# A graph network on one core: standardizing by ScalarE as scale and offset, kept transposed x feeds the node layer, two matrices made one

## The diff under test

In both stages ScalarE does the standardizing, as Identity activations with a scale (the power) and an offset that VectorE computes for a whole chunk (`centre`, minus mean times power); in the hidden stage this is done in place in `x_nm`. Only the very last standardizing stays with VectorE. Buffers of moments go from 2 to 5 sets. The transposed x is copied out of PSUM once, into `xT`, which gets a row of ones and feeds the node layer as well as, much later, the first update layer. The hidden rows get two buffers, and the last chunk is handled in two parts. The second message layer and the aggregate's part of the first update layer are multiplied into one matrix `w_both` during the second count pass; x's part of the first update layer for chunk 0 no longer waits for the end of the edge stage. Affine steps of the last chunk move from GpSimd to VectorE, and the buffers of the update stage (PSUM, `updT`, the sum with x) become two of each.

```diff
-        xT = within(at4, NP)[0:D, :]
+        xT = within(at4, NP)[0:DA, :]
...
+        hid_rows = [hid_nm, hid[:, RING - 1, 0:C, 0:D2]]
...
-        stage_x = stage[0:DA, :].rearrange("f (c n) -> f c n", c=C)
-        t3 = stage[:, 0:C * D].rearrange("p (c f) -> p c f", c=C)
-        updT = okey_all[0:DA, 0:2 * CN].bitcast(F32)
+        updT = [okey_all[0:DA, 0:2 * CN].bitcast(F32), stage[0:DA, :]]
...
+        centre = sb("centre", [P, 5, C])
...
+        w_msg2T = sb("w_msg2T", [D, DA])
+        w_both = sb("w_both", [DA, D])
...
+        PARTS = [(c, 0, C) for c in range(NC - 1)] + [(NC - 1, 0, HALF), (NC - 1, HALF, C)]
...
-            for c in range(NC):
-                sp.wait_ge(node2.copied, c + 1)
-                sp.dma_start(hidden_rows[:, c * C:(c + 1) * C, :], hid_nm[:, :, :]).then_inc(node2.stored, 16)
+            for n, (c, a, b) in enumerate(PARTS):
+                sp.wait_ge(node2.copied, n + 1)
+                sp.dma_start(hidden_rows[:, c * C + a:c * C + b, :], hid_rows[c % 2][:, a:b, :]).then_inc(node2.stored[c % 2], 16)
...
-            for n, one in enumerate((stage_x[D:DA, :, :], updT[D:DA, :], hid[:, :, :, D2:D2 + 1])):
-                if n:
-                    pool.wait_ge(s_bias_rows, n)
+            for c in range(NC):
+                if c:
+                    pool.wait_ge(node2.rstd, c)
+                nc.gpsimd.memset(xT[D:DA, c * CN:(c + 1) * CN], 1.0).then_inc(s_bias_rows, 1)
+                pool.wait_ge(s_bias_rows, c + 1)
+                if c >= 2:
+
+                    pool.wait_ge(node2.normed, c - 1)
+                power(c % 2, c, node2.var, node2.rstd)
+            pool.wait_ge(node2.rstd, NC)
+            for n, one in enumerate((hid[:, :, :, D2:D2 + 1], updT[0][D:DA, :], updT[1][D:DA, :])):
+                pool.wait_ge(s_bias_rows, NC + n)
                 nc.gpsimd.memset(one, 1.0).then_inc(s_bias_rows, 1)
-            for c in range(NC):
-                power(node2, 0, c)
-            pool.wait_ge(node2.stored, 16 * NC)
+            for k in range(2):
+                pool.wait_ge(node2.stored[k], 16 * sum(c % 2 == k for c, a, b in PARTS))
...
-            power(node3, 0, 0)
-            affine(0)
-            for c in range(NC - 1):
-                power(node3, 0, c + 1)
-                power(node3, 1, c)
-                affine(c + 1)
-            power(node3, 1, NC - 1)
+
+            def outer_power(c):
+                if c >= 3:
+                    pool.wait_ge(node3.out_done, c - 2)
+                power(2 + c % 3, c, node3.outer_var, node3.outer_rstd)
+
+            for c in range(NC):
+                if c >= 2:
+                    pool.wait_ge(node3.normed, c - 1)
+                power(c % 2, c, node3.var, node3.rstd)
+                if c >= 1:
+                    affine(c - 1)
+                if c >= 2:
+                    outer_power(c - 2)
+            outer_power(NC - 2)
+            outer_power(NC - 1)
...
+                if isinstance(c, int) and c == NCC - 4:
+                    pe.wait_ge(s_weights, 176)
+                    nc.tensor.transpose(psum[0:D, 0, 0:DA], w_msg2_sb[:, :], ident[0:DA, 0:DA]).then_inc(s_both, 1)
+                if isinstance(c, int) and c == NCC - 2:
+                    pe.wait_ge(s_both_kept, 1)
+                    nc.tensor.matmul(psum[0:DA, 1, 0:D], w_msg2T[:, :], w_upd1a_sb[:, :], start=True, stop=True)\
...
             pe.wait_ge(count2.done, 1)
-            pe.wait_ge(s_bias_rows, 3)
...
-                for j in range(C):
-                    mm = nc.tensor.transpose(turned_x[0:D, j, :], t2[:, j, :], ident[:, :])
+                for j in range(a, b):
+                    mm = nc.tensor.transpose(turned_x[0:D, j, :], x_nm[:, c * C + j, :], ident[:, :])
...
                     pe.wait_ge(node2.copied, c)
-                for j in range(C):
-                    mm = nc.tensor.matmul(hid_ps[:, j, :], stage_x[:, j, :], w_node_sb[:, :], start=True, stop=True)
+                for j in range(a, b):
+                    at = (c * C + j) * P
+                    mm = nc.tensor.matmul(hid_ps[:, j, :], xT[:, at:at + P], w_node_sb[:, :], start=True, stop=True)
                 mm.then_inc(node2.product, 1)
...
-            for c in range(NC):
-                turn_x(c)
+            for n, (c, a, b) in enumerate(PARTS):
+                turn_x(n, c, a, b)
                 if c + 2 < NC:
                     turn_sums(c + 2)
-                hidden_chunk(c)
+                hidden_part(n, c, a, b)
...
+            def update_ps(c, q):
+                return psum[0:D, (0 if c % 2 else 2) + q, 0:CN // 2]
+
+            def first_update_layer(c):
+                if c >= 2:
+                    pe.wait_ge(node3.hidden, c - 1)
                 for q in range(2):
                     at = c * CN + q * (CN // 2)
-                    mm = nc.tensor.matmul(psum[0:D, q, 0:CN // 2], w_msg2_sb[:, :], acc[:, at:at + CN // 2],
-                                          start=True, stop=True)
-                mm.then_inc(node3.turned, 1)
-
-            def first_update_layer(c):
-
-                if c:
-                    pe.wait_ge(node3.hidden, c)
+                    nc.tensor.matmul(update_ps(c, q), w_upd1x_sb[:, :], xT[0:D, at:at + CN // 2], start=True, stop=False)
+                if c == 0:
+                    pe.wait_ge(pass3.done, 1)
                 for q in range(2):
                     at = c * CN + q * (CN // 2)
-                    nc.tensor.matmul(psum[0:D, 2 + q, 0:CN // 2], w_upd1x_sb[:, :], xT[:, at:at + CN // 2],
-                                     start=True, stop=False)
-                pe.wait_ge(node3.x_staged, c + 1)
-                for q in range(2):
-                    mm = nc.tensor.matmul(psum[0:D, 2 + q, 0:CN // 2], w_upd1a_sb[:, :],
-                                          aggT[:, q * (CN // 2):(q + 1) * (CN // 2)], start=False, stop=True)
-                mm.then_inc(node3.x_turned, 1)
+                    mm = nc.tensor.matmul(update_ps(c, q), w_both[:, :], acc[:, at:at + CN // 2], start=False, stop=True)
+                mm.then_inc(node3.x_added, 1)
...
+
+            pe.wait_ge(pre_added, 2 * NG)
+            first_update_layer(0)
             for c in range(NC):
-                first_update_layer(c)
                 if c + 1 < NC:
-                    second_message_layer(c + 1)
+                    first_update_layer(c + 1)
                 second_update_layer(c)
...
-            def copy_hidden(c):
-                act.wait_ge(node2.x_turned, c + 1)
-                nc.scalar.copy(stage_x[0:D, :, :], turned_x[0:D, :, :]).then_inc(node2.x_staged, 1)
-
-                nc.scalar.copy(xT[:, c * CN:(c + 1) * CN],
-                               psum[0:D, 2:4, :].rearrange("p b n -> p (b n)")[:, 0:CN]).then_inc(node2.x_kept, 1)
-                act.wait_ge(node2.product, c + 1)
-                if c:
-                    act.wait_ge(node2.stored, 16 * c)
-                nc.scalar.copy(hid_nm[:, :, :], hid_ps).then_inc(node2.copied, 1)
+            act.wait_ge(s_both, 1)
+            nc.scalar.copy(w_msg2T[:, :], psum[0:D, 0, 0:DA]).then_inc(s_both_kept, 1)
+            act.wait_ge(s_both, 2)
+            nc.scalar.copy(w_both[:, :], psum[0:DA, 1, 0:D]).then_inc(s_both_kept, 1)
+
+            def norm_x(n, c, a, b):
+                act.wait_ge(node2.scaled, c + 1)
+                for j in range(a, b):
+                    x_tile = x_nm[:, c * C + j, :]
+                    last = nc.scalar.activation(x_tile, x_tile, ACT.Identity, bias=centre[:, c % 2, j:j + 1],
+                                                scale=rstd[:, c % 2, j:j + 1])
+                last.then_inc(node2.normed, 1)
+
+            def keep_x(n, c, a, b):
+                act.wait_ge(node2.x_turned, n + 1)
+                nc.scalar.copy(xT[0:D, c * CN + a * P:c * CN + b * P],
+                               psum[0:D, 2:4, :].rearrange("p b n -> p (b n)")[:, a * P:b * P]).then_inc(node2.x_kept, 1)
+
+            def copy_hidden(n, c, a, b):
+                act.wait_ge(node2.product, n + 1)
+                if c >= 2:
+                    act.wait_ge(node2.stored[c % 2], 16 * (c // 2))
+                nc.scalar.copy(hid_rows[c % 2][:, a:b, :], hid_ps[:, a:b, :]).then_inc(node2.copied, 1)
 
             act.wait_ge(count2.done, 1)
-            for c in range(NC):
-                copy_hidden(c)
+            for n, part in enumerate(PARTS):
+                norm_x(n, *part)
+                if n:
+                    copy_hidden(n - 1, *PARTS[n - 1])
+                keep_x(n, *part)
+            copy_hidden(len(PARTS) - 1, *PARTS[-1])
...
             def update_gelu(c):
-                act.wait_ge(node3.x_turned, c + 1)
-                if c:
-                    act.wait_ge(node3.product, c)
-                nc.scalar.activation(updT[0:D, :].rearrange("f (q n) -> f q n", q=2), psum[0:D, 2:4, 0:CN // 2],
...
+                act.wait_ge(node3.x_added, c + 1)
+                if c >= 2:
```

(183 more changed lines are left out.)

65 lines of the change are left out of this document (17 added, 48 removed).

## The program it belongs to

```python
_o = jnp.argsort(dst, stable=True)
src = src[_o]; dst = dst[_o]
...
neigh1 = mean_agg(h); neigh2 = mean_agg(neigh1)      # mean over the incoming edges
x = _layernorm(x + L * neigh1 + (1.0 - L) * neigh2)  # L = 0.5
...
edge_input = jnp.concatenate([x[src], edge_attr], axis=-1)
messages = _gelu(edge_input @ mW1 + mb1) @ mW2 + mb2
gates = jax.nn.sigmoid(_gelu(edge_input @ gW1 + gb1) @ gW2 + gb2)
aggregated = jax.ops.segment_sum(messages * gates, dst, num_segments=x.shape[0])
combined = jnp.concatenate([x, aggregated], axis=-1)
update = _gelu(combined @ uW1 + ub1) @ uW2 + ub2
h = x + update
x = _layernorm(x + layernorm_with_gain_and_offset(h))   # eps 1e-05 in both
```

## The kernel as it stood

| | |
|---|---|
| median of 3 executions | 3305.85 us (3305.09 to 3313.89) |
| profiled execution: its time, its span | 3305.23 us, 3303.4 us |
| mean granted TensorE clock | 0.833 |
| busy: TensorE, VectorE, ScalarE, GpSimd | 74%, 63%, 25%, 67% |
| hidden stage, VectorE, one chunk | mix 0.86 and 0.86 us, moments 1.22, 0.58 and 0.17 us, standardize 1.77 us, copy into x 0.51 us |
| hidden stage, VectorE, last chunk | its standardize starts at 1218.66 us; the copy after it ends at 1220.97 us |
| first edge group | VectorE adds its edge part at 1245.89 us |
| update stage, VectorE, one chunk | add 0.86 us, moments 1.22, 0.58 and 0.53 us, standardize 1.76 us; moments 1.22, 0.58 and 0.17 us, standardize 1.75 us |
| update stage, VectorE, last operation | starts at 3293.91 us, 1.77 us long |
| ScalarE | GELU of 128x768 841 ns; tanh of 128x8 0.30 us |

### One profiled run, no edit

The page is one execution under the profiler, slowest core; times in us unless marked ns, Lnnn a source line. Parts: engine busy times, 40 slices in busy tenths (PEclk is TensorE's granted clock), DMA queues, the critical chain, the costliest instruction groups (busy, mean ns, idle before and its releaser), DMA issues. The chain is left out here.

```text
span 3303.4 us, 64113 instructions
## 1 busy us (share of the span) xinstructions
PE 2432.7 (74%) x15525; PEld 2062.9 (62%) x15526; DVE 2072.9 (63%) x4709; ACT 832.0 (25%) x1142; POOL 2196.8 (67%) x2202
## 2 busy tenths in 40 slices
PE   6999999998999965666666666666666666666655
PEld 4777777776877755555555565555555665556653
DVE  9999999985333364555555555555555555555557
ACT  5555555541000021121212121211221121212121
POOL 0757556405777627777777777777777777777755
PEclk9999999998999977777777777777777777777777
DMA  6544444417887613333333333333333333333321
GB/s 160 176 170 171 156 172 161 158 59 244 283 286 275 240 62 94 94 96 94 95 94 95 94 95 94 95 95 95 94 94 95 94 95 94 95 94 96 94 66 30
DMA packets 215428, 416.57 MB, mean 126 GB/s; under 512 B 81203, under 2 KB 167196, under 8 KB 202062
## 3 DMA queue, kind: packets, MB, share of 16 engines
q0 software_dynamic: 103104, 198.02, 23.1%
q1 hardware_dynamic: 107950, 216.27, 18.9%
q10 hardware_dynamic: 4320, 1.65, 0.2%
HBM read 317.63 MB, written 98.11 MB: 126 GB/s over the span
## 5 line engine op out<-in xcount | busy, mean ns | idle before, releaser
L727 POOL DMA_INDIRECT room<-hidden_table,idx x1572 | 1487.0, 946 | 494.0 <-issue 493.1
L1030 PE MATMUL psum<-w_edge_sb,ea_sb 128*128 128x192 f32 x3232 | 920.1, 465 | 479.0 <-DVE room L1807 477.6
L1030 PEld LDWEIGHTS psum<-w_edge_sb,ea_sb 128*128 128x128 f32 x3232 | 850.4, 288 | 503.2 <-DVE room L1807 488.4
L828 PE MATMUL psum<-x,room 128*128 128x291 bf16 (+1 forms) x5488 | 765.7, 288 | 10.4 <-DVE x L1581 6.0
L687 POOL DMA_INDIRECT room<-x_table,row_index x480 | 535.1, 1115 | 328.6 <-issue 142.8
L1176 ACT ACTIVATE room<-room 128x768 f32<-128x768 f32 x404 | 335.9, 841 | 1397.3 <-DVE room L1807 1152.4
L828 PEld LDWEIGHTS psum<-x,room 128*128 128x128 f16 x5488 | 535.4, 98 | 168.4 <-DVE x L1581 7.3
L1807 DVE TENSOR_TENSOR room<-room,psum 128x768 f32<-128x768 f32 (+1 forms) x404 | 359.3, 931 | 408.1 <-DMA room<-hidden_table,idx 395.0
L1011 PE MATMUL psum<-ol,room 128*97 128x64 f32 x3224 | 336.7, 261 | 259.2 <-DVE ol L1828 259.2
L1011 PEld LDWEIGHTS psum<-ol,room 128*97 128x97 f32 x3224 | 312.6, 175 | 325.5 <-issue 280.2
L1138 ACT CAST room<-psum 128x784 f16<-128x784 f32 x448 | 362.1, 812 | 323.1 <-PE psum L821 322.2
(11 more groups left out here) (208 smaller groups left out, 1242.2 us busy)
## 6 DMA issues: line engine op xcount, KB each, us to landing
counts<-room SPq DMA_DIRECT2D x52, 1568.0 KB, 5.4
room<-counts SPq DMA_DIRECT2D x52, 1568.0 KB
key<-hidden_table SPq DMA_DIRECT2D x3000, 0.8 KB
key<-hidden_table ACTq DMA_DIRECT2D x2120, 0.8 KB
ea_sb<-in_ea SPq DMA_DIRECT2D x202, 128.0 KB, 2.4
room<-hidden_table,idx POOLq DMA_INDIRECT x1572
room<-x_table,row_index POOLq DMA_INDIRECT x480
hidden_table<-room SPq DMA_DIRECT2D x7, 672.0 KB, 3.5
```

The costliest lines, as they stand in the source:

```text
L727: pool.indirect_dma_start(hid[:, k, t, 0:D2], None, hidden_table, bass.IndirectOffsetOnAxis(ap=idx[:, k, t:t + 1].bitcast(U32), axis=0),). ...
L828: mm = nc.tensor.matmul(psum[0:CW, bank, 0:3 * width], slab[:, t * CW:(t + 1) * CW], x3[:, t, :, 0:width], start=(t == 0), stop=(t == NT - 1))
L1030: mm = nc.tensor.matmul(pre_ps[h][:, t, :], ea_sb[:, k, h * P:h * P + P], w_edge_sb[:, t, :], start=True, stop=True)
```

## Timing with the edit

The edit hardly moved the run time (-0.44%).

The changed kernel takes 3291.24 us (median of 6, 3289.49 to 3294.58) against 3305.47 us for the kernel before, measured alongside (median of 6): a ratio of 0.9956, 95% interval 0.9945 to 0.9967. The profiled execution has a span of 3287.8 us against 3303.4. Faster, but by 14 us where 34 were forecast, and outside the forecast range of 3260 to 3288 us.

The account below looks back on a forecast made before the run. VectorE was taken to bound both changed stages, the limit then passing to ScalarE with TensorE and to GpSimd. Some 11 us from the hidden stage and 23 from the update stage make 34: 3272 us, range 3260 to 3288.

Parts of the forecast that it names:

- the six periods of the hidden stage: Hidden stage: VectorE needs some 4.2 us, the period falls from 6.21 to 5.0 us a chunk, six periods give 7 us.
- the drain of the update stage: End of the update stage: last chunk's affine on VectorE and a shorter drain bring 5 us.
- The mechanism: Update stage: without two standardizings of 1.76 us VectorE needs about 6 us; GpSimd becomes the limit at about 7.0.
- the 14 forecast: Update stage: chunks 9.06 us apart fall to about 7.0; 7 chunks give 14 us.
- ScalarE with TensorE: Hidden stage's next limit after VectorE: seven scaled activations, two copies and waits for TensorE, estimated at 5.0 us a chunk.
- The edge stage: After the hidden stage: the gathers and all edge groups move up by some 11 us.
- The two small terms of the hidden stage: Hidden stage: first transposes no longer waiting for GpSimd's fills, 2 us, and the shorter tail, 2 us more.
- The first transposes without GpSimd's fills: Start of the hidden stage: the first transposes no longer wait for GpSimd's fills, 2 us.
- The shorter tail: End of the hidden stage: a shorter tail brings 2 us.
- The start of the update stage: Update stage: one matrix less with its copy, and x's share multiplied early, shorten the start by 4 us.
- about 0.3 us each: Scaled activation on ScalarE: about 0.3 us; at 0.7 us instead, the strongest way to slower, the kernel ends at 3325 us.

## Looking back

### Why the prediction was right in direction and wrong in size

The kernel was forecast to get 34 us faster, to 3272 us (range 3260 to 3288); it got 14 us faster, to 3291.24. Between the profiled executions 18.4 us of the 34 are missing: 9.6 in the six periods of the hidden stage, 5.6 in the drain of the update stage, 3.0 at its start, the rest in small differences.

**The main cause of what was gained: two standardizings of a chunk left a full VectorE in the update stage.** Six periods there take 37.0 us where they took 50.3, 13.3 us of the 15.6 by which the profiled execution got shorter (3287.8 us against 3303.4). Before, VectorE was busy for 33.9 of 36.1 us in the middle of the stage. When VectorE was given these two steps back and all else of the change was kept, the six periods took 53.3 us and the kernel 3307.32 us, 1.0003 times the kernel before. The mechanism was forecast rightly, down to the engine that becomes the next limit: GpSimd is busy for 29.1 of 32.2 us in the middle of the stage, beside a VectorE that is full as well. That the 13.3 us come so near the 14 forecast is in part luck: the forecast took seven periods of 9.06 us falling to 7.0, while there are six, which averaged 8.4 us before and 6.2 after.

**Where the expected gain of the hidden stage went: into a new wait.** The prediction added up the work of each engine and let the limit pass from VectorE to "ScalarE with TensorE", at 5.0 us a chunk, so that six periods would save 7 us. This is the step that failed: they took 40.3 us where they had taken 37.7, 2.6 us more. ScalarE's own work was close to the estimate (2.61, 1.28 and 0.90 us a chunk, 4.8 together), but before a standardizing it waited 1.7 to 2.2 us for its offset, in five of the six periods. The offset of a chunk stands in VectorE's program behind the mix of the next chunk; the mix needs sums that TensorE turns only after the transposes that wait for ScalarE. Before the change VectorE took the moments of the next chunk (L1670) while TensorE transposed (L984) and turned sums (L974), and its next mix (L1695) followed without a wait:

```profile
1189.28 0.97 PE L984 MATMUL psum<-ident,t 128*96 128x128 f32 x7 [0.60 <-DVE t L1683]
...
1189.87 1.22 DVE L1670 BATCH_NORM_STATS2 bn<-x_nm 128x6 f32<-128x96 f32 x7
...
1190.08 0.74 PE L974 MATMUL psum<-ident,acc 96*128 96x96 f32 x7
...
1191.88 0.85 DVE L1695 TENSOR_TENSOR t<-psum,inv_deg 128x672 f32<-128x672 f32 x1
```

It waited for turned sums for only 5.2 us in the whole stage; now the moments come while ScalarE standardizes, and VectorE waits 17.9 us. So the waits close to a lap through ScalarE, TensorE and VectorE: standardizing, transposes, turning of sums, mix, offset, and the next standardizing. The lap takes 6.2 us where the transposes take 0.97 us (granted clock 0.85 over the lap) and 7.5 us where they take 1.70 us (0.67; in one such lap TensorE was busy for 7.25 of 7.5 us, and the product of the chunk before held the transposes back by 0.4 us); the average of 6.7 us is above the 6.3 before. The clock alone does not explain it: by an estimate from these rows, six laps of 6.23 us would be 37.4 us, as long as the 37.7 before. With only the order on TensorE exchanged, so that the sums are turned first, the steady period fell to 4.88 us, the estimate's size, at a granted clock of 1.00, and the stage from 73.59 to 68.39 us; with the standardizing given back to VectorE the period was 5.87 us in the steady part; with the product on TensorE cut to half its width it was still up to 7.54 us. So the loss is the order of waits, not the load of ScalarE or the product. The edge stage was forecast to begin some 11 us earlier; its first addition came 3.2 us earlier.

**The two small terms of the hidden stage held, one of them with help.** The first transposes without GpSimd's fills were put at 2 us and brought 2.1; before the change TensorE waited 3.88 us there until GpSimd's fills had ended. The shorter tail was put at 2 us and brought 3.1; in part that is clock, as the last chunk's product took 4.85 us before (granted clock 0.50) and 1.57 and 1.24 us in its two parts after (1.00), and no run separates the two.

**The start of the update stage was forecast 4 us shorter and is 1.0 shorter.** The forecast rested on one matrix less, and on x's share of the first update layer being multiplied early, before the edge stage has ended. In TensorE's program that share stands behind the last window product of the edge stage, so it is early only by the wait for the last addition into `acc`. Timeline of TensorE after:

```profile
3212.53 1.54 PE L1051 MATMUL psum<-ol,room 128*97 128x64 f32 x8 [2.00 <-DVE ol L1889]
3213.86 3.25 PE L1093 MATMUL psum<-room,w_upd1x_sb 96*96 96x448 f32 x4
3216.90 2.25 PE L1098 MATMUL psum<-acc,w_both 97*96 97x448 f32 x4
3218.99 1.67 PE L1093 MATMUL psum<-room,w_upd1x_sb 96*96 96x448 f32 x4
3220.50 1.67 PE L1098 MATMUL psum<-acc,w_both 97*96 97x448 f32 x4
3222.00 1.70 PE L1107 MATMUL psum<-w_upd_sb,okey 97*128 97x96 f32 x14
```

The share began at 3213.86 us, 0.35 us before the last addition into `acc`, so nearly all of it lay on the path. The first GELU did begin 2.55 us sooner after that addition (4.98 us against 7.53 before the change), but the second layer of chunk 0 (the last line) queued behind the whole first layer of chunk 1, which took 1.5 us of this back.

**The drain was forecast 5 us shorter and is 0.6 us longer.** The prediction counted a saving for the last chunk's affine steps on VectorE and a shorter drain; it did not follow the last chunks through the queues. The chain of waits after, in order of time (start, length, who):

```profile
3263.92 1.49 POOL rstd L722
3265.41 1.58 POOL room L764
...
3267.12 1.60 POOL room L764
3268.72 1.46 POOL rstd L722
...
3270.28 1.22 DVE bn L1737 x7
...
3272.38 0.77 DVE room L1944
...
3273.17 0.87 DVE room L1945
...
3274.49 1.23 DVE bn L1737 x7
...
3276.70 0.47 ACT room L1305
...
3277.52 1.80 ACT room L1305 x5
...
3279.34 0.33 DVE room L1753
```

GpSimd, full through the stage, reaches the outer power of chunk 4 only at 3268.72 us, behind the affine steps of chunk 5. VectorE waits 3.1 us for it, then runs moments of chunk 5, the moved affine and moments of chunk 6 in one row, and at last waits 2.7 us more for ScalarE, which standardizes chunk 5 only after them. Outer results now trail the inner ones by three chunks where it was one, so more is left to drain. This reading rests on the traces alone; no run took the drain apart.

### What to carry to other kernels

Work per engine tells the period of a pipeline only if no lap of waits is longer: before moving a step to another engine, write down its operands' way back, engine by engine and in the order of each program, and add up the lap. Where such a lap binds, an exchange of two steps in the program of a third engine can bring more than taking work off the engine that looked full: here the exchange took 5.2 us off the hidden stage, while giving the standardizing back to VectorE changed that stage by 0.9 us. Count start and drain by the same walk: an early product is early only as far as its place in the engine's program.

### What the runs showed of the hardware

A VectorE operation on SBUF alone can stand still for as long as a GpSimd operation runs. The timeline after shows a small operation, 128x7:

```profile
3237.60 0.17 DVE L1743 TENSOR_SCALAR var_eps<-mean_var 128x7 f32<-128x7 f32 x1
...
3239.38 1.60 POOL L764 TENSOR_TENSOR room<-room,ln_gb_sb 128x672 f32<-128x672 f32 x1
3239.61 1.40 DVE L1743 TENSOR_SCALAR var_eps<-mean_var 128x7 f32<-128x7 f32 x1
```

It took 0.17 us in one place and 1.40 us in another, where it ended at 3241.01 us, with the GpSimd operation (3240.98 us); this happened for five of fourteen, 1.02 to 1.40 us each. When VectorE standardized in the update stage, one row of seven took 4.34 us in place of 1.76. Not every operation is held: batch-norm statistics of 128x96 from SBUF took 1.22 us a row beside the same GpSimd operations as elsewhere. The Trainium skill, "SBUF — State Buffer", section "SBUF: two separate sides", says that GpSimd shares a port pair with VectorE operations that run in a 2-port mode or have two SBUF inputs, and that whichever starts first has the pair "for the whole instruction". The ends at 3241.01 and 3240.98 us agree with that; no row shows the mode in which the small operation ran. The kernel before showed such a row as well, beside GpSimd's last affine steps:

```profile
3285.76 4.35 DVE L1683 TENSOR_SCALAR room<-room,mean_var,rstd 128x96 f32<-128x96 f32 x7
```

After the change the standing still takes about 1 us of VectorE's 6.4 us period in the update stage, and the prediction had no term for it; no run isolates what it costs the kernel.

A scaled activation with one offset and one scale for each partition took 454 ns for 128x96; in a row of seven (2.61 us in all) one began 0.36 us after the other, where about 0.3 us each had been forecast. The Trainium skill, "ScalarE: Activation LUTs", section "What ACT_TABLE_LOAD costs", states 280 ns plus 0.833 ns an element where the offset is such an operand, 93 ns more for a further one, and an overlap of 93 ns back to back. An estimate from that page's figures is 453 ns alone and 0.36 us in a row; the trace agrees with both. Identity and GELU alternate in the update stage without a single table load; the two loads of the whole program, 1.28 us each, stand elsewhere, as before.
